# A two-layer graph attention kernel on one core: the softmax factor of the second layer moved into the residual, the last step's context in f32 with its statistics on ScalarE, and x loaded ahead of later weights in the first step

**Profile.** One profiled execution on the slowest core, in us unless ns is written; L12 is line 12 of the kernel. 1 busy time (PEld: TensorE's weight loads), 2 busy tenths in 40 slices (PEclk: granted clock), 3 DMA queues, 4 the chain that ended last, 5 costly groups with the idle time before them and its releaser, 6 DMA issues.

```text
span 2264.9 us, 39385 instructions
## 1 busy us (share of the span) xinstructions
PE 2242.1 (99%) x13276; PEld 1872.2 (83%) x13276; DVE 1842.1 (81%) x5500; ACT 1218.9 (54%) x3478; POOL 991.6 (44%) x1148
## 2 busy tenths in 40 slices
PE   9999999999999999999999999999999999999997
PEld 6788888888888888888888888888888888888885
DVE  6778888878888888888787888888888888888876
ACT  5555555655555555556555555555565555555553
POOL 0254344553445543445533455434455334454334
PEclk9999999999999999999999999999999999999999
DMA  7333333333333333334343333333433333333331
GB/s 243 115 128 108 126 117 131 128 112 130 112 131 122 131 109 124 118 135 131 109 130 108 131 121 131 110 124 117 134 125 115 127 113 128 121 131 112 115 105 42
DMA packets 189657, 277.45 MB, mean 123 GB/s; under 512 B 24592, under 2 KB 126096, under 8 KB 185232
## 3 DMA queue, kind: packets, MB, share of 16 engines
q1 hardware_dynamic: 188880, 273.90, 36.5%
q10 hardware_dynamic: 576, 1.05, 0.2%
HBM read 166.28 MB, written 108.59 MB: 121 GB/s over the span
## 4 chain that ended last, share of the span: by engine, by line
PE 95%; DVE 2%; DMA 1%; ACT 1%; POOL 0%; issue 0%; SPq 0%; DVEq 0%
PE bank L249 27%; PE bank L251 26%; PE bank L250 26%; PE bank L502 5%; PE bank L515 5%; PE bank L538 5%; PE bank L442 1%; DVE x1n L1219 0%; DMA turn_dram<-turned 0%; DMA probsT<-turn_dram 0%; ACT probs L846 0%; DMA v_sb<-in_wk 0%; DVE turned L1149 0%; SPq L311 0%; DVE probs L1130 0%
## 5 line engine op out<-in xcount | busy, mean ns | idle before, releaser
L1479 POOL TENSOR_TENSOR probs<-probs,rcp 128x512 f32<-128x512 f32 x256 | 290.9, 1151 | 875.7 <-DVE rcp L1140 875.7
L846 ACT ACTIVATE probs<-probs,nmax 128x128 f32<-128x128 f32 x1024 | 397.3, 390 | 173.2 <-DVE nmax L1130 172.3
L1219 DVE STREAM_TRANSPOSE x1n<-x1T 32x512 f32<-32x512 f32 x496 | 348.6, 703 | 37.3 <-DMA out<-x1n 29.9
L1487 POOL TENSOR_TENSOR x_lo<-xT_land,x_hi 128x512 fp32r<-128x512 f32 x124 | 168.9, 1394 | 332.0 <-ACT x_hi L792 332.0
L1130 DVE CUSTOM_DVE_ANT_0 probs<-bank,bias 128x128 f32<-128x128 f32 x1024 | 227.2, 286 | 3.2 <-issue 0.3
L249 PE MATMUL bank<-x_hi,wk_hi 128*128 128x512 f32 x512 | 203.1, 397 | 2.2 <-DVE x_lo L1061 2.0
L249 PE MATMUL bank<-x_hi,wm_hi 128*128 128x512 f32 x512 | 205.0, 400 | 0.0
L830 ACT ACTIVATE k_sb<-bank,cols 128x512 f32<-128x512 f32 x128 | 88.3, 690 | 216.6 <-PE bank L251 216.6
L249 PE MATMUL bank<-wv_hi,x_hi 128*128 128x512 f32 x512 | 203.5, 397 | 0.2 <-ACT q_sb L835 0.2
L249 PE MATMUL bank<-wc_hi,x_hi 128*128 128x512 f32 x512 | 203.6, 398 | 0.0
L869 ACT ACTIVATE g_sb<-bank,consts 128x512 f32<-128x512 f32 x128 | 87.4, 683 | 211.7 <-PE bank L251 209.4
(11 more groups left out here) (151 smaller groups left out, 5357.0 us busy)
## 6 DMA issues: line engine op xcount, KB each, us to landing
turn_dram<-turned SPq DMA_DIRECT2D x128, 512.0 KB, 2.6
probsT<-turn_dram SPq DMA_DIRECT2D x512, 128.0 KB, 2.7
xn<-in_x SPq DMA_DIRECT2D x126, 256.0 KB, 3.2
xT_land<-in_xT SPq DMA_DIRECT2D x31, 1024.0 KB, 7.3
out<-x1n SPq DMA_DIRECT2D x124, 256.0 KB, 2.0
adj_sb<-in_adj SPq DMA_DIRECT2D x32, 256.0 KB, 3.1
c_rows<-c_dram SPq DMA_DIRECT2D x32, 256.0 KB, 3.2
at_dram<-scratch SPq DMA_DIRECT2D x30, 256.0 KB, 2.0
```

Of the source, the lines that this page charges most:

```text
L846: op = nc.scalar.activation(probs[:, k, :], probs[:, k, :], ACT.Exp, bias=nmax[:, k:k + 1], scale=-1.0, accum_out=sums[:, k:k + 1])
L1219: op = nc.vector.transpose(x1n[b * BLK:(b + 1) * BLK, :, :] .rearrange("p g (c a s) -> p a c g s", c=C, a=P // BLK)[:, a, :, :, :], x1T[a ...
L1479: nc.gpsimd.tensor_tensor(probs[:, half, :], probs[:, half, :], rcp[:, half].unsqueeze(2).to_broadcast([P, HALF, P]), ALU.mult)\
L1487: nc.gpsimd.tensor_tensor(x_lo[:, c, :], xT_land[(t + 1) % 2][:, c, :], x_hi[:, c, :].bitcast(f32), ALU.subtract).then_inc(s["pool_x"], 1)
```

**Old kernel.**

| | before |
|---|---|
| time, median of 3 runs | 2267.24 us (2266.69 to 2268.29) |
| the profiled execution's own time | 2266.87 us |
| span in the profile | 2264.9 us |
| TensorE busy (PE) | 2242.1 us, 99% |
| VectorE busy (DVE) | 1842.1 us, 81% |
| ScalarE busy (ACT) | 1218.9 us, 54% |
| GpSimd busy (POOL) | 991.6 us, 44% |
| TensorE's granted clock, mean | 0.996 |
| chain that ended last | PE 95%, DVE 2%, DMA 1%, ACT 1% |

**Computes.**

```python
def layer0(x, adjacency, W_q, b_q, W_k, b_k, W_v, b_v, w_g, b_g):
    Q = (x @ W_q + b_q).reshape(B, N, H, hd)          # K and V likewise; H = 8, hd = 64
    scores = jnp.einsum('bihd,bjhd->bhij', Q, K) / jnp.sqrt(jnp.float32(hd))
    a = x @ w_g[:D]
    c = x @ w_g[D:]
    scores = scores + (a[:, :, None] + c[:, None, :] + b_g + jnp.log(adjacency + 1e-9))[:, None, :, :]
    attn = jax.nn.softmax(scores, axis=-1)
    return jnp.einsum('bhij,bjhd->bihd', attn, V).reshape(B, N, D) + x

def layer1(node_fts, rel_edges, Wq, bq, Wk, bk, Wc, gamma, beta):
    q = node_fts @ Wq + bq
    k = node_fts @ Wk + bk
    scores = jnp.einsum('bod,bid->boi', q, k) / math.sqrt(512)
    mask = rel_edges == 0
    attn = jax.nn.softmax(jnp.where(mask, -1e+18, scores), axis=2)
    attn = jnp.where(mask, 0.0, attn)
    ctx = jnp.einsum('boi,bie->boe', attn, node_fts) @ Wc
    x = node_fts + ctx
    mu = jnp.mean(x, axis=-1, keepdims=True)
    var = jnp.mean(jnp.square(x - mu), axis=-1, keepdims=True)
    return (x - mu) * jax.lax.rsqrt(var + 1e-05) * gamma + beta
```

**Change tried.** In all steps of layer 1 the mask tile goes: the masked scores are now the larger of score and a penalty (1e18 where there is no edge, about -3e38 where there is one), in one operation for each graph, without the addition that followed. The exponentials are no longer multiplied by the reciprocal sum; the factor (zero for a row without edges) is applied to the context when it is added to the residual.

In the last step the penalties are computed earlier, the attention is turned straight after the exponential, and `y` and the turned attention stay in f32, so that each context is one f32 matmul of 512 columns and no low parts are made. The contexts are issued between the parts of the last two `y`. For graphs 0 to 2 ScalarE takes sum and sum of squares of the centred rows; graph 3 keeps VectorE's statistics. GpSimd only computes the reciprocal standard deviation; VectorE subtracts the mean and multiplies by gamma (`center`), then scales and adds beta (`finish`).

In the first step parts 2 and 3 of x move from the ScalarE queue to the SyncE queue, ahead of all weight chunks but the first of k, and `wake` runs 5 matmuls of 512 columns in place of 12 of 128.

```diff
-            for c in range(2):
-                load_columns(v_sb, wk, "k", c)
-                load_columns(xT_land[1], wq, "q", c)
+            load_columns(v_sb, wk, "k", 0)
+            for d in range(2, C):
+                sp.dma_start(xT_land[0][:, d, :], xT[0:P, d * COLS:(d + 1) * COLS]).then_inc(s_x0[d], 16)
+            load_columns(xT_land[1], wq, "q", 0)
+            load_columns(v_sb, wk, "k", 1)
+            load_columns(xT_land[1], wq, "q", 1)
...
-                    if g < 2:
-                        sp.wait_ge(s["pool_out"], nth("pool_out", t, g))
-                    else:
-                        sp.wait_ge(s_last, 2 * (g - 1))
+                    sp.wait_ge(s_fin, g + 1)
                     store(t, g)
...
+            def context_last(t, g):
+
+                pe.wait_ge(s["act_y"], nth("act_y", t, g))
+                nc.tensor.matmul(ctx_bank(g, LAST)[:, :], attT_last[:, g * P:(g + 1) * P], x1T[:, g, :],
+                                 start=True, stop=True).then_inc(s["pe_ctx"], 1)
...
             def turn_attention(u, stage):
 
-                pe.wait_ge(s["dve_att1"], nth("dve_att1", u))
+                pe.wait_ge(s["act_exp1"], nth("act_exp1", u))
...
                 y_whole(t, 1, LAST)
+                turn_attention(t, LAST)
                 pe.wait_ge(s_rows_act, 4)
-                y_whole(t, 2, LAST)
-                turn_attention(t, LAST)
+                y_part(t, 2, 0, LAST)
+                y_part(t, 2, 1, LAST)
+                pe.wait_ge(s["act_tp"], nth("act_tp", t))
+                context_last(t, 0)
+                pe.wait_ge(s["act_y"], nth("act_y", t, 0))
+                context_last(t, 1)
+                y_part(t, 2, 2, LAST)
+                y_part(t, 2, 3, LAST).then_inc(s["pe_y"], 1)
                 y_part(t, 3, 0, LAST)
                 y_part(t, 3, 1, LAST)
+                context_last(t, 2)
                 y_part(t, 3, 2, LAST)
                 y_part(t, 3, 3, LAST).then_inc(s["pe_y"], 1)
-                pe.wait_ge(s["dve_tp"], nth("dve_tp", t))
-                for g in range(GG):
-                    context(t, g, LAST)
+                context_last(t, 3)
...
                 pe.wait_ge(s_zero, 1)
-                for i in range(12):
-                    nc.tensor.matmul(bank[7][:, 0:P], ln_adj[:, 0, :], ln_adj[:, 0, :], start=True, stop=True)
+                for i in range(5):
+                    nc.tensor.matmul(bank[7][:, :], ln_adj[:, 0, :], flat(ln_adj), start=True, stop=True)
...
-            for d in range(C):
+            for d in range(2):
...
+            def moments(v, g):
+
+                junk = turned[:, :, :, :].rearrange("p b k s -> p (b k s)")[:, D:2 * D]
+                act.wait_ge(s["dve_res"], nth("dve_res", v, g))
+                if g > 0:
+                    act.wait_ge(s_mom, 3 * g)
+                nc.scalar.activation(junk, rows_land(v)[:, g, :], ACT.Copy,
+                                     accum_out=lnst[:, g, 3:4]).then_inc(s_mom, 1)
+                act.wait_ge(s_mom, 3 * g + 1)
+                nc.scalar.activation(lnst[:, g, 0:1], lnst[:, g, 3:4], ACT.Copy, scale=-1.0 / D).then_inc(s_mom, 1)
+                act.wait_ge(s_mom, 3 * g + 2)
+                nc.scalar.activation(junk, rows_land(v)[:, g, :], ACT.Square, bias=lnst[:, g, 0:1],
+                                     accum_out=lnst[:, g, 1:2]).then_inc(s_mom, 1)
...
@@ -881,14 +910,14 @@
                 act.wait_ge(s["pe_y"], nth("pe_y", u, GG - 1 if stage == BEFORE and g >= 2 else g))
                 if g >= 2 and stage == STEPS:
                     act.wait_ge(s["pe_ctx"], nth("pe_ctx", u, g - 2))
-                nc.scalar.activation(y_split(g, stage)[0], y_bank(g, stage)[:, :], ACT.Copy)\
-                  .then_inc(s["act_y"], 1)
+                nc.scalar.activation(x1T[:, g, :] if stage == LAST else y_split(g, stage)[0],
+                                     y_bank(g, stage)[:, :], ACT.Copy).then_inc(s["act_y"], 1)
...
@@ -975,11 +1004,12 @@
                 y_out(t, 0, LAST)
                 exp1(t)
                 y_out(t, 1, LAST)
+                att1T_high(t, LAST)
+                moments(t, 0)
                 y_out(t, 2, LAST)
-                att1T_high(t, LAST)
+                moments(t, 1)
                 y_out(t, 3, LAST)
-                for g in range(GG):
-                    norm(t, g)
+                moments(t, 2)
...
-            nc.vector.memset(ln_adj[:, 0, :], 0.0).then_inc(s_zero, 1)
+            nc.vector.memset(flat(ln_adj), 0.0).then_inc(s_zero, 1)
...
-            def masked_scores(u, stage=STEPS):
-
-                adj_u = adj_sb[u % 2]
+            def penalties(u, land):
+
+                nc.vector.tensor_scalar(land, flat(adj_sb[u % 2]), 0.0, 1.0, ALU.is_equal, ALU.subtract)\
+                  .then_inc(s["dve_pen"], 1)
+                dve.wait_ge(s["dve_pen"], nth("dve_pen", u))
+                nc.vector.tensor_scalar(land, land, BIG, MASKED, ALU.mult, ALU.add).then_inc(s["dve_mask"], 1)
+
+            def masked_scores(u, land, stage=STEPS):
+
                 dve.wait_ge(s["dve_r"], nth("dve_r", u, 3))
-                nc.vector.tensor_scalar(flat(mask), flat(adj_u), 0.0, None, ALU.not_equal)
-                nc.vector.tensor_scalar(scratch[:, :], flat(adj_u), 0.0, MASKED, ALU.is_equal,
-                                        ALU.mult).then_inc(s["dve_mask"], 1)
+                if stage != LAST:
+                    penalties(u, land)
                 dve.wait_ge(s["dve_mask"], nth("dve_mask", u))
                 dve.wait_ge(s["pe_sa"], nth("pe_sa", u, C - 1))
                 for g in range(GG):
                     op = nc.vector.scalar_tensor_tensor(out=att1[:, g, :],
                                                         in0=sa_bank(stage)[:, g * P:(g + 1) * P],
-                                                        scalar=r_c[:, g:g + 1], in1=mask[:, g, :],
-                                                        op0=ALU.add, op1=ALU.mult)
+                                                        scalar=r_c[:, g:g + 1], in1=land[:, g * P:(g + 1) * P],
+                                                        op0=ALU.add, op1=ALU.max)
                 op.then_inc(s["dve_sa"], 1)
                 dve.wait_ge(s["dve_sa"], nth("dve_sa", u))
-                nc.vector.tensor_tensor(flat(att1), flat(att1), scratch[:, :], ALU.add)\
-                  .then_inc(s["dve_sub"], 1)
-                dve.wait_ge(s["dve_sub"], nth("dve_sub", u))
                 nc.vector.tensor_reduce(nmax1, att1[:, :, :], AX.X, ALU.min).then_inc(s["dve_max1"], 1)
 
-            def attention1(u):
+            def factors1(u):
+
                 dve.wait_ge(s["act_exp1"], nth("act_exp1", u))
-                nc.vector.reciprocal(rcp1, sums1).then_inc(s["dve_rcp1"], 1)
+                nc.vector.reciprocal(sums1, sums1).then_inc(s["dve_rcp1"], 1)
                 dve.wait_ge(s["dve_rcp1"], nth("dve_rcp1", u))
-                for g in range(GG):
-                    op = nc.vector.scalar_tensor_tensor(out=att1[:, g, :], in0=att1[:, g, :],
-                                                        scalar=rcp1[:, g:g + 1], in1=mask[:, g, :],
-                                                        op0=ALU.mult, op1=ALU.mult)
-                op.then_inc(s["dve_att1"], 1)
+                nc.vector.scalar_tensor_tensor(out=rcp1, in0=nmax1, scalar=MASKED, in1=sums1,
+                                               op0=ALU.is_lt, op1=ALU.mult).then_inc(s["dve_att1"], 1)
...
@@ -1305,8 +1336,10 @@
                 dve.wait_ge(s["pe_ctx"], nth("pe_ctx", v, g))
                 if stage == LAST:
                     dve.wait_ge(s["act_nrm"], nth("act_nrm", v - 1, g))
-                nc.vector.tensor_tensor(rows[:, g, :], ctx_bank(g, stage)[:, :], rows[:, g, :], ALU.add)\
-                  .then_inc(s["dve_res"], 1)
+                dve.wait_ge(s["dve_att1"], nth("dve_att1", v))
+                nc.vector.scalar_tensor_tensor(out=rows[:, g, :], in0=ctx_bank(g, stage)[:, :],
+                                               scalar=rcp1[:, g:g + 1], in1=rows[:, g, :],
+                                               op0=ALU.mult, op1=ALU.add).then_inc(s["dve_res"], 1)
...
-            def affine(v, g):
+            def residual_last(v, g):
+
                 rows = rows_land(v)
-                dve.wait_ge(s["act_nrm"], nth("act_nrm", v, g))
-                nc.vector.tensor_tensor(rows[:, g, :], rows[:, g, :], gamma_b[:, :], ALU.mult).then_inc(s_last, 1)
-                dve.wait_ge(s_last, 2 * (g - 2) + 1)
-                nc.vector.tensor_tensor(rows[:, g, :], rows[:, g, :], beta_b[:, :], ALU.add).then_inc(s_last, 1)
+                dve.wait_ge(s["pe_ctx"], nth("pe_ctx", v, g))
+                dve.wait_ge(s["act_nrm"], nth("act_nrm", v - 1, g))
+                dve.wait_ge(s["dve_att1"], nth("dve_att1", v))
+                nc.vector.scalar_tensor_tensor(out=rows[:, g, :], in0=ctx_bank(g, LAST)[:, :],
```

(114 more changed lines are left out.)

**Effect.** The kernel needs nearly the same time, 0.25% less.

| | before | changed |
|---|---|---|
| median of 12 runs | 2267.72 us | 2262.06 us (2261.01 to 2264.29) |
| ratio to before, 95% interval | | 0.9975 (0.9966 to 0.9984) |
| the profiled execution's own time | 2266.87 us | 2261.41 us |
| span in the profile | 2264.9 us | 2259.6 us |
| TensorE / VectorE busy | 2242.1 / 1842.1 us | 2242.9 / 1795.5 us |

The change makes the kernel 5.7 us faster, 0.25%. The timeline of the last step, with the lines that answer to the earlier trace rows: the masked scores, the last context matmul (one f32 matmul is two records), the one VectorE statistic that is left, and the last two affine operations.

What follows compares the result with a forecast made beforehand. TensorE was taken to bound the middle of the kernel, busy 2126.23 of 2130 us. From 2267.24 us, 5.5 us for the last step and 0.5 us for the first came off: 2261.2 us, range 2258.8 to 2263.6.

Steps and rivals of the forecast that it cites:

- The forward walk through the last stage: Last step, after the pair scores: last context ends near 2251.1, affine operations near 2256.7 against 2262.2, 5.5 us less.
- the removed 1.82 us addition: Last step's chain: the addition after the masked scores goes first, so the exponential ends near 2240.2.
- The VectorE work taken out of every step returns nothing: Middle of the kernel: VectorE work removed from every step was hidden behind TensorE, so no gain.
- The first step's 0.5 us: Start: a wake until x arrives saves up to 1.4 us, but wm's low part limits it; 0.5 us counted.
- The prediction's way to no gain: ScalarE's moments hold up copies of y and contexts; later SyncE loads delay the first step 1 us: about 2265 us.

Runs made afterwards that it cites:

- the factor alone: The kernel before with only the new masked scores and the softmax factor in the residual, in all steps: 2266.39 us, ratio 0.9992 (0.9984 to 1.0001).

**Why the prediction was right on the time, and where its steps missed.**

The prediction was 2261.2 us (2258.8 to 2263.6) and the measured median 2262.06 us against 2267.72 us. The main cause is the one it named, the end of the last step: from the first masked score to the last VectorE operation 25.53 us became 19.40 us, 6.1 us less, where 5.5 us were forecast. The rest of the sum came out by errors that cancel, and that is luck.

- **The forward walk through the last stage was right.** It put the last context 14.4 us behind the first masked score and the last affine operation 5.6 us behind that. Measured: 14.37 and 5.03 us. ScalarE's statistics took 1.8 us a graph and held no context up: the only wait there, 0.69 us ahead of the last context, was for the copy of y itself, which began as soon as y was there.
- **What it named first as saving there did not save.** It counted the removed 1.82 us addition as the first gain. With only the masked scores and the softmax factor changed, the stage took 25.35 us, 0.2 us less. TensorE had the y of the third graph (its rows times Wc) to do meanwhile, and the turning of the attention waited behind that. What the removal is worth together with the rest was not measured: the changed kernel turns the attention 3.8 us behind the first masked score instead of 6.8, ahead of that y, and its contexts between the parts of y need it. The contexts end even later than before (14.37 against 12.98 us behind the first masked score), as an f32 context takes 0.90 us against 0.69 us for its three fp32r matmuls, and the last one waits 0.69 us for its copy. What saves is behind and between them: with the old statistics and affine part put back, and nothing else, the stage took 23.54 us, so the new ones (sums on ScalarE, normalisation, gamma and beta folded into two VectorE operations for each graph, GpSimd freed of them) give 4.1 us; with all contexts put behind y it took 21.24 us, so issuing them between the parts of y gives 1.8 us.
- **Why the new statistics and affine part give so much.** This is read from rows, not tested piece by piece. Before, VectorE was done with its last statistic at 2254.5 us and stood idle for 2.86 us: GpSimd did gamma and beta of the first graph from 2252.66 to 2255.26 and only then the reciprocal deviations of the last two, for which ScalarE's normalisation waited. Then two of VectorE's four affine operations took 1.78 and 1.74 us beside GpSimd operations, against 0.69 us after GpSimd had stopped, 2.1 us in sum. Now each takes about 0.75 us, with GpSimd doing only one-column work. These two costs alone are as large as the 4.1 us, so taking gamma and beta off GpSimd may be most of the gain, and the sums on ScalarE little of it. No run separates the two.
- **"The VectorE work taken out of every step returns nothing" was wrong by about 1 us.** TensorE's busy share of 2126.23 in 2130 us was read as no room. But some steps hold a small wait for the attention's low part, which VectorE makes late when the attention comes back late from DRAM. The removed work lets the store of the attention go out 1.1 us earlier against TensorE's work; trips of over 6.3 us delayed the context matmul before, by 0.7, 1.6 and 1.0 us in sum in three kernels, and trips of up to 7.4 us delay nothing now. The stretch between step 3 and step 31 took 2040.7 us in the mean of three kernels with the old attention and 2039.3 us in the mean of five with the new one. The delays explain 1.1 us of the 1.4 us in the mean. With three and five single profiles and a spread of 1.5 to 2.6 us inside each group, the size is rough; the waits for the low part are gone in all five.
- **The first step's 0.5 us came out in one profile and not in the others, and a store near 70 us cost more than it.** In the profile of the changed kernel the first q projection came 1.7 us earlier (the prediction counted at most 1.4), the wait for the low part of wm's last chunk (wm is layer 1's weights of q and k multiplied together) cut this to 0.55 us, and a k matmul of the second step came at 66.22 us against 66.77. In the three other profiled kernels with the same first step that matmul came at 66.80, 67.23 and 68.72 us, the latest behind a wait of 1.8 us for wm's low part. So the 0.5 us is not shown. Nor is it shown that the longer wake is what keeps the clock up. Between 8.4 and 12 us the granted clock was 0.53 (the 1.2 GHz level for most of it) in the kernel before and 1.00 (2.4 GHz) in all six kernels with a longer wake, but also 1.00 in the one with the old wake and the new softmax factor, where TensorE had stood idle for 1.26 us ahead of the first projection, against 1.98 us before.
- **A cost that the sum had no term for.** The new wake alone (the matmuls of zeros ahead of the first projection), put into the kernel before, made it 3.2 us slower (2272.08 against 2268.87 us, ratio 1.0014, 1.0005 to 1.0023). It has 28 fewer TensorE instructions (20 in place of 48), and with them a 16 KB packet of an instruction queue moved from 68.1 to 71.5 us, into the 512 KB store of the turned probabilities. In this stretch TensorE starts a matmul with its weight load each 0.23 us, so 28 instructions are about 3.2 us of its work, an estimate that fits the 3.5 us. The store took 4.7 instead of 2.6 us, and TensorE waited 5.3 instead of 2.9 us for the loads behind it (probsT). With the change as a whole the store took 4.3 us and the 0.55 us gain became a 1.4 us loss. With nine short and three long wake matmuls in the changed kernel, the old number of instructions, the packet was back at 68.0 us, the store at 2.6 us, and the time 2259.67 us. Over the eight traces no store without such a packet took more than 3.1 us, and all 215 that took more had one.
- **The sum.** By the two profiles: last stage -6.1, first step -0.55, slow store near 70 us +1.95, middle -1.1, a second slow store near 2185 us (4.05 against 3.19 us) +0.6, together -5.2 us, against a difference of the spans of 5.3 us. The prediction's way to no gain had the statistics in the way of the contexts, which did not happen, and late loads in the first step by 1 us. This profile shows no such delay, but the changed kernel with the old statistics, whose first step is the same, had its k matmul of the second step 1.95 us later than before. The cost of the slow stores had no place in the prediction.

The Trainium skill, in "Runtime: NRT & Kernel Launch", section "Instruction fetch mechanics", says that an engine's instructions are refilled in blocks of 16 KiB (256 instructions) through a DMA queue that the sequencer drives. This trace agrees on the size: the 105 packets of queue q8 carry 1.72 MB, 16.4 KB each. The same page of the Trainium skill calls the cost of crossing a block mostly hidden. TensorE did not stop at the packet of 71.5 us, but the store beside it took 4.7 us instead of 2.6, and the wait that followed was not hidden.

What stays open, besides the share of each part in the 4.1 us: how much is lost behind the long wait for probsT. With the wake alone the matmuls behind that wait came 2.8 us late and those of the next step 3.9 us late, with the granted clock at 0.91 between 60 and 100 us against 0.96; but 0.91 also stood behind the short wait of the factor alone, so it does not follow the length of the wait. That one late DMA engine makes the store slow is inferred from the single packets at its end; the trace does not name the engines. That the packet is TensorE's follows from its moving with the number of TensorE instructions; the trace does not name its owner.

**What to carry to other kernels.**

Where a chain runs beside a busy engine, walk both forward to the point where they meet and price only what is left; an operation removed from the shorter side gives nothing by itself. At the end of a kernel look for the engine that the others wait for behind the last matmul, and for operations that take longer beside another engine's (here 1.78 against 0.69 us on VectorE beside GpSimd). When a change adds or drops instructions early in a long unrolled program, look in the new profile at where the instruction queue's packets fall against each DMA round trip that an engine waits for.

**What the runs showed of the hardware that was not expected.**

- One 16 KB packet of the instruction queue lengthens a 512 KB store over 16 DMA engines near 70 us from 2.6 us to 3.6 to 4.7 us (five kernels against three). With the new wake matmuls alone, which leave out 28 instructions of no use to the result, the kernel was 3.2 us slower.
- Four f32 matmuls of 512 columns in a row took 3.59 us at full clock (contexts behind all of y), 0.90 us each, against 0.69 us for the three fp32r ones that each replaces.
